# Rings of 24 places in the last two gather passes, and a fill of zeros after each gather in the last three

**Trace summary.** The page is one execution under the profiler, slowest core; times in us unless marked ns, Lnnn a source line. Parts: engine busy times, 40 slices in busy tenths (PEclk is TensorE's granted clock), DMA queues, the critical chain, the costliest instruction groups (busy, mean ns, idle before and its releaser), DMA issues. The chain is left out here.

```text
span 7212.9 us, 126078 instructions
## 1 busy us (share of the span) xinstructions
PE 5412.5 (75%) x23276; PEld 3583.3 (50%) x23277; DVE 4496.5 (62%) x12188; ACT 1859.1 (26%) x3217; POOL 4436.4 (62%) x4493
## 2 busy tenths in 40 slices
PE   5467676779999998998888887986666665666664
PEld 4434343447777765775555554543333333333332
DVE  8878787747777776987777774664443333443335
ACT  3200000028888872023333332440000000000000
POOL 1377777737777773006777772007777777777774
PEclk8577777889999998579999998995555555555555
DMA  3144444443333331333333335112221114111112
GB/s 95 36 117 125 122 123 125 132 116 109 103 103 104 103 104 25 114 132 107 105 104 105 105 105 95 32 33 63 64 61 51 51 51 49 52 52 51 52 51 69
DMA packets 310616, 612.38 MB, mean 85 GB/s; under 512 B 90042, under 2 KB 164102, under 8 KB 310344
## 3 DMA queue, kind: packets, MB, share of 16 engines
q0 software_dynamic: 185408, 469.86, 24.8%
q1 hardware_dynamic: 125064, 141.13, 6.4%
HBM read 566.94 MB, written 50.13 MB: 86 GB/s over the span
## 5 line engine op out<-in xcount | busy, mean ns | idle before, releaser
L854 PE MATMUL bank<-ring,oh 128*128 128x128 f32 x3552 | 1400.0, 499 | 893.5 <-DMA ring<-fwd_table,stage_i 326.1
L854 PEld LDWEIGHTS bank<-ring,oh 128*128 128x128 f32 x3552 | 888.2, 311 | 1405.5 <-DVE acc L1847 792.4
L1847 DVE TENSOR_TENSOR acc<-bank,acc 128x128 f32 x1776 | 517.7, 291 | 1190.8 <-PE bank L854 1185.2
L610 POOL DMA_INDIRECT ring<-h_table,stage_i x888 | 860.5, 969 | 375.5 <-PE bank L927 191.1
L610 POOL DMA_INDIRECT ring<-fwd_table,stage_i x888 | 871.2, 981 | 336.7 <-issue 246.7
L610 POOL DMA_INDIRECT ring<-bwd_table,stage_i x888 | 859.0, 967 | 274.6 <-issue 153.0
L1811 DVE TENSOR_TENSOR acc<-bank,acc 128x256 f32 x1776 | 753.4, 424 | 349.1 <-PE bank L927 229.8
L1272 ACT ACTIVATE ring<-big 128x889 f16<-128x889 f16 x840 | 874.0, 1041 | 200.3 <-PE bank L938 165.6
L938 PE MATMUL bank<-ring,big 128*128 128x445 f16 (+1 forms) x3360 | 773.7, 352 | 0.0
L1822 DVE TENSOR_SCALAR oh<-iota,d_loc,d_norm 128x128 f32<-128x128 f32 x1776 | 660.0, 375 | 75.8 <-DVE big L1919 20.3
L636 POOL DMA_INDIRECT big<-x_and_degree,stage_i x536 | 548.3, 1023 | 201.6 <-issue 112.1
(11 more groups left out here) (437 smaller groups left out, 7561.5 us busy)
## 6 DMA issues: line engine op xcount, KB each, us to landing
big<-places_in_block SPq DMA_DIRECT2D x111, 256.0 KB, 3.5
acc<-places_in_block SPq DMA_DIRECT2D x74, 384.0 KB, 3.5
ring<-h_table,stage_i POOLq DMA_INDIRECT x888
ring<-fwd_table,stage_i POOLq DMA_INDIRECT x888
ring<-bwd_table,stage_i POOLq DMA_INDIRECT x888
big<-x_and_degree,stage_i POOLq DMA_INDIRECT x536
h_table<-hq SPq DMA_DIRECT2D x50, 128.0 KB, 1.7
x_table<-ring SPq DMA_DIRECT2D x25, 256.0 KB, 2.1
```

The costliest lines, as they stand in the source:

```text
L610: pool.indirect_dma_start(out=gbuf[:, u % RING, 0:width], out_offset=None, in_=table, in_offset=bass.IndirectOffsetOnAxis(ap=stage_i[:, v, ...
L854: pe.matmul(bank[u % 4][:, 0:width], oh[:, u % 4, :], gbuf[:, u, 0:width], start=True, stop=True).then_inc(S["mm"], 1)
L1847: dve.tensor_tensor(to, bank[u % 4][:, 0:width], to, ALU.add).then_inc(S["accd"], 1)
```

**Starting point.**

| what | value |
|---|---|
| time, median of 3 runs | 7207.48 us (7206.11 to 7207.76) |
| time of the profiled execution, and its span | 7214.66 us, 7212.9 us |
| TensorE busy: matmul, weight load | 5412.5 us (75%), 3583.3 us (50%) |
| VectorE busy | 4496.5 us (62%) |
| ScalarE busy | 1859.1 us (26%) |
| GpSimd busy | 4436.4 us (62%), 4493 instructions |
| DMA packets, bytes | 310616, 612.38 MB |

**Reference program.**

```python
# third layer: a message per edge, from both of its nodes
h = concat([x[row], x[col]])
msgs = silu(h @ W1.T + b1) @ W2.T + b2
agg = segment_sum(msgs, row)              # then a mean and a GRU step
# fourth layer: two sums of 128 columns each
y_forward  = segment_sum((x @ W_f.T)[row] * ew[:, None], col)
y_backward = segment_sum((x @ W_b.T)[col] * ew[:, None], row)
out = layernorm(x + concat([y_forward, y_backward]) + bias)
```

**Change tried.** In passes 4 and 5 the ring has 24 places of 128 columns, laid over the same buffer, and TensorE waits for the landing once for four tiles, as in pass 3. In passes 3 to 5 GpSimd follows each gather by a memset of zeros to 256 columns of `tile_oh`, each behind a wait for the memset before it, and an increment.

```diff
+        last_rows = ring[:, 0:SPAN * P].rearrange("p (r f) -> p r f", f=P)
...
+        spacer = tile_oh[:, :, :].rearrange("p g b -> p (g b)")[:, 0:256]
...
-        landed_before = lambda k, r: THIRD_BASE + (GROUP * 16 * TURNS if r < GROUPS else 0) + 16 * OCTETS * (k - 3)
+        landed_before = lambda k, r: THIRD_BASE + GROUP * 16 * TURNS * (k - 2)
...
+            pool.sem_inc(S["spaced"], 1)
+            def space(n):
+                pool.wait_ge(S["spaced"], n + 1)
+                apart(pool, S["pool_waited"])
+                pool.memset(spacer, 0.0).then_inc(S["spaced"], 1)
...
                     pool.indirect_dma_start(out=third_place(u), out_offset=None, in_=q_dram,
                                             in_offset=bass.IndirectOffsetOnAxis(ap=stage_i[:, v, u % RING:u % RING + 1], axis=0)).then_inc(gd[u // GROUP], 16)
+                    space(i * SPAN + u + 0)
...
-            gathers(3, fwd_dram, P, S["mm"], 2 * T)
-            gathers(4, bwd_dram, P, S["mm"], 3 * T)
+            def last_gathers(k, table):
+                with pool.Fori(0, TURNS) as i:
+                    for u in range(SPAN):
+                        v = u // RING
+                        if u % RING == 0:
+                            pool.wait_ge(S["staged"], i * 3 + STAGED[k] + v + 1)
+                        pool.wait_ge(S["mm"], i * SPAN + T * (k - 1) + u + 1 + RING - SPAN)
+                        apart(pool, S["pool_waited"])
+                        pool.indirect_dma_start(out=last_rows[:, u, :], out_offset=None, in_=table,
+                                                in_offset=bass.IndirectOffsetOnAxis(ap=stage_i[:, v, u % RING:u % RING + 1], axis=0)).then_inc(gd[u // GROUP], 16)
+                        space(i * SPAN + u + T * (k - 3) + T)
+            last_gathers(3, fwd_dram)
+            last_gathers(4, bwd_dram)
...
-            def scatter_pass(k, kk, width):
-                with pe.Fori(0, OCTETS) as i:
-                    for u in range(RING):
-                        n = i * RING + T * kk + u
+            def scatter_pass(k, kk):
+                with pe.Fori(0, TURNS) as i:
+                    for u in range(SPAN):
+                        n = i * SPAN + T * kk + u
                         if u % 2 == 0:
                             pe.wait_ge(S["one_hot"], n + 2)
-                        pe.wait_ge(gd[u], i * 16 + landed_before(k, u) + 16)
+                        if u % GROUP == 0:
+                            pe.wait_ge(gd[u // GROUP], i * (16 * GROUP) + landed_before(k, u // GROUP) + 16 * GROUP)
                         pe.wait_ge(S["accd"], n + 1)
-                        pe.matmul(bank[u % 4][:, 0:width], oh[:, u % 4, :], gbuf[:, u, 0:width],
+                        pe.matmul(bank[u % 4][:, 0:P], oh[:, u % 4, :], last_rows[:, u, :],
                                   start=True, stop=True).then_inc(S["mm"], 1)
```

More of the change, by code:

```diff
@@ L301, in build @@
         n_sb = oh[:, 8:12, :].rearrange("p r n -> p (r n)").rearrange("p (q n) -> p q n", q=2)
-        names = """consts pads_set edges_in weights_in wt_turned wt_copied wt_stored dve_chain pe_chain
+        spacer = tile_oh[:, :, :].rearrange("p g b -> p (g b)")[:, 0:256]
+        names = """spaced consts pads_set edges_in weights_in wt_turned wt_copied wt_stored dve_chain pe_chain
         waited pool_waited act_waited first_staged totals_ready listed signs codes win_free acc_clear sums_ready sums_t sums_c sums_done sort_low sort_high sort_mm sort_out places table_in degrees locs_out locs_ready di_oh di_mm di_z root
@@ L1148, in _ @@
             staggered(pe, PAIRS, 5, state_turn)
-            scatter_pass(3, 2, P)
-            scatter_pass(4, 3, P)
+            scatter_pass(3, 2)
+            scatter_pass(4, 3)
         @block.scalar
```

**Forecast.** GpSimd's pace was taken to bound passes 3 to 5, its period growing to 1.43 us. Pass 3 adds 155 us and passes 4 and 5 add 253 us: from 7207 to about 7615 us, range 7440 to 7850.

**Effect.** The edit cost 7.1% of the run time.

The changed kernel takes 7723.81 us (median of 8 runs, 7720.58 to 7730.87) against 7207.64 us for the kernel before in the same comparison: a ratio of 1.0715, 95% interval 1.0704 to 1.0727, 516 us slower. The profiled execution has a span of 7717.4 us against 7212.9 us. The forecast was 7615 us, in the range 7440 to 7850.

The account below looks back on a forecast made before the run.

Parts of the forecast that it names:

- That GpSimd bounds the three passes: Passes 3 to 5: GpSimd's pace sets the time; 888 gathers at 1.25 us are 1110 us, against pass 3's 1115.
- How a fill adds up with the gap: Passes 3 to 5: a fill begins when its gather ends, and the next gather begins 0.16 us after the fill.
- The sizes: Pass 3 grows by 155 us, passes 4 and 5 together by 253 us: 408 us slower in all.
- The fill with its gap: Behind each gather of passes 3 to 5: 0.30 + 0.16 us, taken as 0.48 us with wait and increment.
- What the longer rings give: Passes 4 and 5: gathers no longer wait for a free place, which brings back at most 67 us.
- The other side: Passes 3 to 5: fill hides in the 0.30 us gap, rings save 67 us: 7140 us; faster chance 0.05.

**Why the prediction was right, and which terms were mis-sized.**

**The main cause.** Passes 3 to 5 go at the pace of GpSimd, which issues one gather after the other. Each gather kept it 0.95 us and the next began 0.30 us later, 1.25 us a tile; with a fill of 256 columns (0.33 us) behind each gather the next begins 0.50 us later, 1.44 us a tile. That is about 0.19 us x 2664 = 506 us, against a measured loss of 516 us. That the two lie so close is in part luck, for other terms nearly cancel: 27 stretches of 1.7 to 1.9 us in which GpSimd does nothing add 45 us, and in passes 4 and 5 shorter waits give back about 9 us and shorter gathers 27 us; 506 + 45 - 9 - 27 = 515 us. Put into the kernel alone, with the old rings, the fills made it 501 us slower. With the new rings and nothing else the kernel took 7162.42 us; with the wait and the increments in place of the fills 7160.78 us, the same; with the fill cut to one column 7211.13 us, at a step of 1.25 us again; its 49 us over the rings alone are such stretches, and they were gone when each fill waited for the fill 8 places back. So what costs is the length of the fill on GpSimd's queue, and beside it the stretches.

**That GpSimd bounds the three passes** was right: with each step 0.19 us longer, pass 3 grew from 1115 to 1299 us and the other two from 2287 to 2613 us, while TensorE and VectorE had the same work and more idle time.

**How a fill adds up with the gap** was right in form. The prediction read off a cast among the gathers of the first pass that the instruction begins at once when the gather ends and that the next gather begins 0.16 us after it; the fill did the same, with 0.17 us. The Trainium skill, "Perfetto Trace Analysis", section "DMA Instruction — SWDGE (GPSIMD)", says that the end which the profiler reports for such a gather is the writing of its last descriptor, and that the instruction completes later. No row here shows the descriptors or that completion. What the rows show is that a fill begins at the recorded end of the gather, and that one of 0.12 us leaves the step at 1.25 us: the 0.30 us between two gathers are not all time in which GpSimd can do nothing else.

**The sizes fell short**, 408 us forecast against 516 us, in three terms. The fill with its gap was taken at 0.48 us (0.30 for the fill, 0.16 behind it, 0.02 for the wait and the increment) and measured 0.493 us (0.328 and 0.165): about 34 us over 2664 gathers. Two errors partly cancel in it: the fill was 0.03 us longer than taken, and the wait and the increment cost nothing. The stretches without work, 27 of them and 45 us together, were not foreseen. And every gather was taken at 0.95 us, where some that meet VectorE's one-hot builds (the instructions that make TensorE's one-hot matrices) take longer; in passes 4 and 5 that is 23 us. Together about 102 of the 108 us.

**What the longer rings give** was bounded at 67 us, and by themselves they gave 53 us (7162.42 against 7215.62 us; both last passes at 1111 us). But the reason was wrong, and that the size came near was luck: the prediction laid what passes 4 and 5 take over 2220 us to gathers that wait for their place, and only 19 gaps in the two passes were over 0.4 us, about 9 us in all. Most of it, 47 us, lay in gathers that were longer, in the mean of pass 4 981 ns before and 947 ns with the new rings; of the 313 long ones before, 301 began while VectorE was building one-hot matrices. With the new rings alone the builds fall elsewhere, and 37 are long. Beside the fills the rings give nothing that the times can tell apart: with fills and the old rings the ratio to the kernel before is 1.0696, with fills and the new rings 1.0715.

**The other side**, that the fill hides wholly in the 0.30 us gap and the time ends at 7140 us, is what a shorter fill does: with one column, and a wait for the fill 8 places back in place of the one just before, the kernel took 7152.87 us, where the kernel before took 7206.51 us on the same chip. A fill of 256 columns is too long for it: 0.33 us, where the whole gap was 0.30 us and 0.17 us still come behind the fill.

**What to carry to other kernels.**

Where one engine's queue sets the pace, read its step from the timeline, start to start, and split it into the instruction and the gap behind it: a short instruction put there may cost nothing, and a longer one costs what it and the gap behind it have beyond the old gap, times the number of steps. A wait for the fill just before looks free, since a whole gather lies between, but here stretches of about 2 us came with it and went with a wait 8 fills back; where a buffer has several places, it is worth trying to wait for the one several places back. And an instruction that is longer in some of its runs than in others is worth a look at what the other engines do at its start.

**What the runs showed of the hardware that was not expected.**

- GpSimd does nothing for 1.7 to 2.1 us once in 96 gathers when a fill waits for the fill just before it: 27 times with the new rings, whether the fill has 256 columns or one. With the old rings and 256 columns it is 25 times, in passes 4 and 5 once in 106 gathers. With the wait 8 fills back (and 8 columns in turn), or with the wait and no fill, there is none. That the sequencer pauses in all kernels, and elsewhere hides it by running ahead of its engine, would explain this, but no row shows the pause itself; what it is stays open. The DMA queue that loads instructions moved 120 packets in the changed kernel, 119 in the one before, and 121 with the wait 8 fills back, where the stretches are gone; so it does not show that they are loads of code.
- Behind a gather of 128 rows a fill of 0.12 us leaves the step at 1.25 us, and costs nothing where it waits 8 fills back (7152.87 us, ratio 0.9926, against 0.9928 with no fill).
- A gather is longer when it begins while VectorE builds one-hot matrices (an instruction of 0.42 us with two inputs in SBUF): up to 1.20 us instead of 0.95 us. In the two last passes of the kernel before, all 292 gathers that began with 0.16 to 0.39 us of a build left were longer, and none of the 740 that began within VectorE's addition, which has one input in PSUM, and outside a build. The long gathers cost 50 us there and 3 us with the new rings alone, though VectorE had the same builds to do.
